# Softplus from Tanh and one logarithm, two norms from one pass, another order of preparation before a Mamba scan

## What was changed

Softplus is computed as max(z, 0) - ln(0.5 + 0.5 tanh(|z|/2)): ScalarE takes Tanh of z/2 straight from PSUM, VectorE makes the magnitude of that and, in a second instruction per tile, max(z, 0) from PSUM; ScalarE takes one Ln in place of Exp and Ln, with a one-element activation ahead of Ln and of Exp, and VectorE subtracts. TensorE's late gate projections wait for max(z, 0) in place of z. The copy of the transposed B moves behind the logarithms. In the first block, the layer norm and the RMS norm behind it both take their factors from one pass of statistics; the normalised rows that the residual needs are written after the flip. VectorE prepares tiles 0 and 1 before the first scan, and tiles 2 and 3 after the first and the second. The diff is cut to its core; declarations of semaphores and of small tiles are left out.

```diff
                 power(2)
-                power(3)
+                for p in range(2):
+                    two = slice(2 * p, 2 * p + 2)
+                    pool.wait_ge(sem["var_ready"], 2 * 3 + 2 * p + 2)
+                    pool.tensor_tensor(rstd_both[:, two], var_both[:, two], minus_half[:, two], ALU.pow)\
+                        .then_inc(sem["rstd_ready"], 1)
+                    pool.tensor_tensor(rstd[:, two], var_eps[:, two], minus_half[:, two], ALU.pow)\
+                        .then_inc(sem["rstd_ready"], 1)
                 for l in range(2):
-                    power(4 + l)
+                    if l == 1:
+                        power(4 + l)
                     for m in range(1, DT):
...
                         conv_silu(m)
-                    load_exp_table()
                     actv.wait_ge(sem["xdbl_ps"], l + 1)
                     rows = DTR + 2 * NS
                     actv.activation(low_rank[0:rows, :], ps[0:rows, 4, :], ACT.Copy).then_inc(sem["low_rank_sb"], 1)
 
                     for m in range(DT):
                         actv.wait_ge(sem["dt_ps"], DT * l + m + 1)
-                        actv.activation(delta[:, m, :], ps[:, m, :], ACT.Identity, bias=b_dt[l][:, m:m + 1])\
-                            .then_inc(sem["z_sb"], 1)
+                        actv.activation(xp[:, m, :], ps[:, m, :], ACT.Tanh, scale=0.5, bias=b_dt_half[l][:, m:m + 1])\
+                            .then_inc(sem["tanh_ready"], 1)
+                    load_table(ACT.Ln, 0)
+                    for m in range(DT):
+                        actv.wait_ge(sem["abs_ready"], DT * l + m + 1)
+                        actv.activation(xp[:, m, :], xp[:, m, :], ACT.Ln, scale=0.5, bias=halves_bias[:, 0:1])\
+                            .then_inc(sem["ln_ready"], 1)
+                    load_table(ACT.Exp, 1)
                     actv.wait_ge(sem["bT_ps"], l + 1)
                     actv.activation(bT.rearrange("p t n -> p (t n)"), ps[:, B_BANK + 1, 0:TT * 2 * NS], ACT.Copy)\
                         .then_inc(sem["bT_sb"], 1)
-                    for m in range(DT):
-                        actv.wait_ge(sem["abs_ready"], DT * l + m + 1)
-                        ins = actv.activation(xp[:, m, :], xp[:, m, :], ACT.Exp, scale=-1.0)
-                    in_order(ins)
-                    for m in range(DT):
-                        actv.activation(xp[:, m, :], xp[:, m, :], ACT.Ln, bias=ones[:, 0:1]).then_inc(sem["ln_ready"], 1)
+
                     def decays(p):
...
             for l in range(2):
+                dve.tensor_scalar(b_dt_half[l][:], b_dt[l], 0.5, None, ALU.mult)
                 in_setup_order(dve.tensor_scalar(decay[l], decay[l], -1.0, None, ALU.mult))
...
 
+                def norm_twice():
+
+                    for p in range(2):
+                        two = slice(2 * p, 2 * p + 2)
+                        for t in (2 * p, 2 * p + 1):
+                            ins = dve.bn_stats(stats[:, t, :], x[:, t, :])
+                        in_order(ins)
+                        for t in (2 * p, 2 * p + 1):
+                            ins = dve.bn_aggr(mean_var[:, t, :], stats[:, t, :])
+                        in_order(ins)
+                        dve.tensor_scalar(var_both[:, two], mean_var[:, two, 1], 1.0 + EPS, EPS * EPS, ALU.mult, ALU.add)\
+                            .then_inc(sem["var_ready"], 1)
+                        dve.tensor_scalar(var_eps[:, two], mean_var[:, two, 1], EPS, None, ALU.add)\
+                            .then_inc(sem["var_ready"], 1)
+                    for t in range(TT):
+                        if t % 2 == 0:
+                            dve.wait_ge(sem["rstd_ready"], 2 * 3 + 2 * (t // 2) + 1)
+                        dve.tensor_scalar(xn[:, t, :], x[:, t, :], mean_var[:, t, 0:1], rstd_both[:, t:t + 1],
+                                          ALU.subtract, ALU.mult).then_inc(sem["xn_ready"], 1)
+
                 def mamba(l):
-                    norm(4 + l, h_res, rms=True, add=None if l == 0 else (2, h_res))
-                    flip_out(5 + l, norm_w[l])
+                    if l == 0:
+                        norm_twice()
+                        flip_out(5, norm_w[0])
+                        for t in range(TT):
+                            if t % 2 == 0:
+                                dve.wait_ge(sem["rstd_ready"], 2 * 3 + 2 * (t // 2) + 2)
+                            dve.tensor_scalar(h_res[:, t, :], x[:, t, :], mean_var[:, t, 0:1], rstd[:, t:t + 1],
+                                              ALU.subtract, ALU.mult).then_inc(sem["xn_ready"], 1)
+                    else:
+                        norm(5, h_res, rms=True, add=(2, h_res))
+                        flip_out(6, norm_w[1])
...
                     for m in range(DT):
-                        dve.wait_ge(sem["z_sb"], DT * l + m + 1)
-                        dve.scalar_tensor_tensor(out=xp[:, m, :], in0=delta[:, m, :], scalar=-1.0, in1=delta[:, m, :],
-                                                 op0=ALU.mult, op1=ALU.max).then_inc(sem["abs_ready"], 1)
-
+                        dve.wait_ge(sem["tanh_ready"], DT * l + m + 1)
+                        dve.scalar_tensor_tensor(out=xp[:, m, :], in0=xp[:, m, :], scalar=-1.0, in1=xp[:, m, :], op0=ALU.mult, op1=ALU.max).then_inc(sem["abs_ready"], 1)
+                        dve.tensor_scalar(delta[:, m, :], ps[:, m, :], b_dt[l][:, m:m + 1], 0.0, ALU.add, ALU.max)\
+                            .then_inc(sem["relu_ready"], 1)
                     for m in range(EARLY_Z, DT):
...
                         dve.wait_ge(sem["xs_ready"], DT * l + s + 1)
-                        dve.scalar_tensor_tensor(out=delta[:, s, :], in0=delta[:, s, :], scalar=0.0, in1=xp[:, s, :],
-                                                 op0=ALU.max, op1=ALU.add).then_inc(sem["delta_ready"], 1)
+                        dve.wait_ge(sem["relu_ready"], DT * l + s + 1)
+                        dve.tensor_tensor(delta[:, s, :], delta[:, s, :], xp[:, s, :], ALU.subtract)\
+                            .then_inc(sem["delta_ready"], 1)
                         dve.wait_ge(sem["delta_ready"], DT * l + s + 1)
...
                     prepare(0)
+                    prepare(1)
                     for p in range(PIECES):
                         if p < DT:
-                            if p == 1:
-                                for m in range(1, DT):
-                                    prepare(m)
+                            if 1 <= p < DT - 1:
+                                prepare(p + 1)
                             inject(p)
...
                 ffn()
-                norm(3, x, dst=h_res)
-                dve.wait_ge(sem["xn_ready"], 4 * 4)
                 mamba(0)
...
                     keep_busy(30 if l == 0 else 14, 0)
-                    flip(5 + l, xn, "xn_ready", 4 * (4 + l) + 1)
+                    flip(5 + l, xn, "xn_ready", (4 * 3, 4 * 5)[l] + 1)
                     pe.wait_ge(sem["flip_sb"], 2 * (5 + l) + 2)
...
                               start=True, stop=True).then_inc(sem["b_first_ps"], 1)
-                    pe.wait_ge(sem["z_sb"], DT * (l + 1))
+                    pe.wait_ge(sem["relu_ready"], DT * (l + 1))
                     for m in range(EARLY_Z, DT):
```

More of the change, by code:

```diff
@@ L81 @@
     in_ps in_sb gate_ready late_z_sb conv5_mid last_tap_ready last_tap_added conv5_done xs_ready xdbl_ps
-    low_rank_sb dt_ps z_sb bT_ps bT_sb b_first_ps abs_ready ln_ready delta_ready du_ready duT_ps duT_sb
+    low_rank_sb dt_ps tanh_ready relu_ready bT_ps bT_sb b_first_ps abs_ready ln_ready delta_ready du_ready duT_ps duT_sb
     c_stored c_even_loaded c_odd_loaded dA_heads dA_ready injected bu_ready bu_ps h_ready hc_ready y_added
@@ L119, in program @@
         magic = sb("magic", [P, 1])
-        scratch = sb("scratch", [P, 1])
+        scratch = sb("scratch", [P, 2])
         minus_half = sb("minus_half", [P, TT])
@@ L186, in program @@
         rstd = sb("rstd", [P, TT])
+        var_both = sb("var_both", [P, TT])
+        rstd_both = sb("rstd_both", [P, TT])
+        halves_bias = sb("halves_bias", [P, 1])
+        b_dt_half = [sb(f"b_dt_half{l}", [P, DT]) for l in range(2)]
         w_e1_f = [side[:].rearrange("p t (e i) -> p (t e) i", i=EH),
@@ L638, in ffn, with load_table @@
                                 .then_inc(sem["q8hT_sb"], 1)
-                def load_exp_table():
-                    actv.activation(scratch[:], ones[:, 0:1], ACT.Exp)
+                def load_table(func, spare):
+                    actv.activation(scratch[:, spare:spare + 1], ones[:, 0:1], func)
                 def mamba(l):
@@ L797, in _ @@
             dve.memset(magic[:], ROUND)
+            dve.memset(halves_bias[:], 0.5)
             in_setup_order(dve.memset(ones[:], 1.0))
```

## The program it belongs to

```python
x = x + _L0_ffn_ref(_layernorm(x), ...)
x = x + _L1_attn_ref(_layernorm(x), ...)      # two Mamba blocks
...
h = x                                          # inside _L1_attn_ref: the normalised rows
for i in range(2):
    h = h + mamba_block(rmsnorm(h, norm_w[i]), ...)
return rmsnorm(h, norm_f_w)

def mamba_block(x, ...):                       # d_inner 512, n 16, dt_rank 64
    xs, res = jnp.split(x @ Wi.T + bi, 2, axis=-1)
    xs = silu(depthwise_conv1d(xs, cw, cb))    # 5 taps
    dlt, B, C = jnp.split(xs @ Wx.T, [dt_rank, dt_rank + n], axis=-1)
    delta = softplus(dlt @ Wdt.T + bdt)
    # scan over time for 16 states: h = exp(delta * A) * h + (delta * xs) * B;  y = sum_n h * C
    y = (selective_scan(xs, delta, -exp(A_log), B, C, D)) * silu(res)
    return y @ Wo.T + bo
```

## The kernel as it stood

| | us |
|---|---|
| median of 3 runs | 2995.53 |
| lowest, highest | 2994.6, 2996.17 |
| profiled execution: its time | 2995.83 |
| profiled execution: its span | 2994.0 |
| TensorE matmul busy in the span | 2621.5 (88%) |
| VectorE busy | 1998.9 (67%) |
| ScalarE busy | 1821.1 (61%) |
| GpSimd busy | 1149.3 (38%) |

### Profiler output for the unedited kernel

How to read it: one execution, slowest core, us unless ns; L and a number is a source line. 1 busy time by engine, 2 the same in 40 slices (tenths; PEclk the granted TensorE clock), 3 DMA queues, 4 the chain that set the end, 5 groups by cost and what they waited for, 6 DMA issues and landing times.

```text
span 2994.0 us, 39785 instructions
## 1 busy us (share of the span) xinstructions
PE 2621.5 (88%) x15074; PEld 1506.8 (50%) x15074; DVE 1998.9 (67%) x2765; ACT 1821.1 (61%) x3535; POOL 1149.3 (38%) x871
## 2 busy tenths in 40 slices
PE   4887989979888798997988879899898877989889
PEld 3653545643565354564356535456336643545633
DVE  5666969754457696975446769697445676968744
ACT  4444959557444495955644459586564446867755
POOL 1101839624210192961411029296141103838613
PEclk9999999999999998999999989899999998989999
DMA  6000101000000010100000001010000000101000
GB/s 183 8 1 15 43 15 43 8 8 1 16 8 1 15 43 15 43 8 8 1 16 8 1 15 43 22 36 8 8 1 9 1 1 22 36 23 42 1 1 8
DMA packets 33339, 58.62 MB, mean 20 GB/s; under 512 B 5607, under 2 KB 23662, under 8 KB 33134
## 3 DMA queue, kind: packets, MB, share of 16 engines
q1 hardware_dynamic: 30958, 53.81, 5.6%
q10 hardware_dynamic: 2176, 2.10, 0.2%
HBM read 53.54 MB, written 2.36 MB: 19 GB/s over the span
## 4 chain that ended last, share of the span: by engine, by line
PE 61%; DVE 19%; ACT 12%; issue 5%; POOL 2%; DMA 0%; SPq 0%; DVEq 0%; ACTq 0%; POOLq 0%
PE ps L1494 15%; PE ps L1537 7%; PE ps L1488 7%; PE ps L1321 5%; ACT region L601 4%; PE ps L1587 4%; PE ps L1251 4%; DVE region L930 4%; PE ps L1335 3%; PE ps L1350 3%; DVE region L1068 2%; PE ps L1243 2%; DVE stats L871 2%; PE ps L1277 1%; DVE region L939 1%
## 5 line engine op out<-in xcount | busy, mean ns | idle before, releaser
L450 POOL TENSOR_TENSOR rstd<-var_eps,minus_half 128x2 f32<-128x2 f32 x72 | 53.4, 741 | 1014.3 <-DVE var_eps L882 887.9
L489 POOL TENSOR_TENSOR region<-region 128x512 f32<-128x512 f32 x256 | 326.5, 1284 | 239.5 <-DVE region L1117 232.3
L695 ACT ACTIVATE region<-region,small 128x510 f32<-128x510 f32 x512 | 368.6, 720 | 42.4 <-DVE region L1117 16.5
L1488 PEld LDWEIGHTS ps<-ident,region 128*128 128x128 f32 x1920 | 246.3, 145 | 290.2 <-issue 222.6
L1321 PE MATMUL ps<-region 128*128 128x256 f32 (+1 forms) x1536 | 374.1, 374 | 9.9 <-ACT region L578 6.2
L601 ACT ACTIVATE region<-ps,region 128x256 f32<-128x256 f32 (+1 forms) x512 | 221.8, 446 | 209.1 <-DVE region L930 209.1
L746 ACT ACTIVATE region<-ps,small 128x1024 f32<-128x1024 f32 x256 | 271.2, 1111 | 118.0 <-PE ps L1537 117.5
L703 ACT ACTIVATE region<-region 128x512 f32<-128x512 f32 x480 | 337.1, 707 | 0.3
L1117 DVE TENSOR_TENSOR_SCAN region<-region,ps 128x512 f32<-128x512 f32 x256 | 312.5, 1221 | 25.2 <-ACT region L695 7.2
L1488 PE MATMUL ps<-ident,region 128*128 128x128 f32 x1920 | 295.1, 278 | 37.8 <-ACT region L703 37.8
L507 POOL TENSOR_TENSOR region<-region 128x512 f32<-128x512 f32 x128 | 162.1, 1266 | 351.4 <-DVE region L1180 351.0
(11 more groups left out here) (252 smaller groups left out, 4934.3 us busy)
## 6 DMA issues: line engine op xcount, KB each, us to landing
region<-c_dram SPq DMA_DIRECT2D x64, 512.0 KB, 3.7
ctx_in<-in_ctx SPq DMA_DIRECT2D x8, 256.0 KB, 3.3
x_in<-in_x SPq DMA_DIRECT2D x8, 256.0 KB, 3.0
w_in<-in_inT SPq DMA_DIRECT2D x2, 1024.0 KB, 8.6
mask_in<-in_mask SPq DMA_DIRECT2D x8, 256.0 KB, 3.6
side<-in_side SPq DMA_DIRECT2D x8, 256.0 KB, 2.9
out<-x ACTq DMA_DIRECT2D x8, 256.0 KB, 2.3
region<-in_w1T SPq DMA_DIRECT2D x1, 1024.0 KB, 6.3
```

The source lines that it names most:

```text
L489: pool.tensor_tensor(h_of[p % HB], h_of[p % HB], c_bc[n // NC % 2][:, n % NC, :], ALU.mult)\
L695: actv.activation(dA[:, p % 2, :].rearrange("p (g t) -> p g t", g=PAIR)[:, :, 1:], delta[:, m, :].rearrange("p (g t) -> p g t", g=PAIR)[:, ...
L1488: ins = pe.transpose(ps[:, BU_BANK + q % 4, of(0, tt)], buT[n % 2][:, tt, m * P:(m + 1) * P], ident[:])
```

## A guess before measuring

The prediction took a serial chain over all engines ahead of each scan, run eight times, as what counts, with ScalarE and VectorE pacing the scan unchanged. 2995.5 - 12.8 (norms) + 6.4 (softplus, order) = 2989 us, range 2980 to 2998.

## Timing with the edit

About level: a run takes 0.31% more time than it did.

| kernel | runs | median us | lowest, highest |
|---|---|---|---|
| before | 12 | 2992.37 | 2982.93, 2996.2 |
| changed | 12 | 3000.18 | 2995.45, 3004.54 |

Changed to before: 1.0031, 95% interval 1.002 to 1.0042. The change makes the kernel slower, by 8 to 9 us. The kernel before took from about 2982 to about 2996 us each time it was measured, mostly near one or the other end, so its median depends on how many executions lay near which. The execution that was profiled took 2995.45 us, the fastest of the twelve, and the one of before 2995.83 us, among its slowest: the two traces are equally long, and where they differ has to be read stage by stage.

What follows compares the result with a forecast made beforehand.

Steps and rivals of the forecast that it cites:

- The norms return 3.2 us a turn, 12.8 in all: First block's norms: flip waits behind 30 fillers, so 1.8 us collected, plus 1.5 us from the clock; four times.
- the clock's 1.5 us: First block's first projections: the shorter gap may keep the granted clock at 1.00 instead of 0.50, worth 1.5 us more.
- The late gate comes 0.5 us later: Before the first scan: the late gate tile waits for four more VectorE instructions, about 0.5 us later.
- ScalarE's quicker chain saves at most the first scan's 0.90 us wait, and the order costs more: First decay some 2 us sooner, scan waited only 0.90; new order delays fourth preparation and scalings, two products slowed.
- Net 0.8 us a block for softplus and order: Softplus and preparation order together: a net cost of about 0.8 us a block, eight times, 6.4 us.
- Sum: everything else stays as it is: Whole kernel: 2995.5 - 12.8 + 6.4 = 2989 us, with no term for other stretches.
- The way to a slower kernel that the forecast named, 3004 us: Clock stays low, norms return 7 us in all; GpSimd holds up both products, 16 us lost; slower given 0.11.

## Afterwards

### Why the prediction was wrong

The forecast was 2989 us, faster by 6 us, as a saving of 12.8 us by the norms and a loss of 6.4 us by softplus and order. It came out at 3000 us, 8 us slower than the kernel before beside it.

**Main cause.** Softplus and the new order, put alone into the kernel before, cost 19.3 us (3005.68 against 2986.35 us; 9 to 23 us by the interval of the ratio), three times the forecast; the norms alone gave back 13.5 us (2972.89 us; 2 to 18 us). In the changed trace the largest part is the late gate, which comes 2.3 us later in a block and not 0.5, 18 us in eight blocks; 1.7 us of the 2.3 are the clock. Both costs lie on one chain. TensorE's late gate projections wait for VectorE's max(z, 0), and TensorE's clock mostly falls behind that wait; VectorE has the gate additions ahead of the preparations; and the new order puts an injection and a scan ahead of the last preparation, which there releases the scalings. With three fillers in the wait the changed kernel took 2991.83 us, with the old order 2973.55 us, with both 2969.78 us, against 3000.18 us for the changed kernel, measured at another time.

- *The norms return 3.2 us a turn, 12.8 in all.* The mechanism held: the flip sat behind the 30 fillers, so of 4 us in VectorE's statistics 2.0 were collected. In the two traces the clock's 1.5 us came in the first turn alone (3.5 us there), since the other turns' first projections had already run at the high clock in the kernel before; the local sum is 9.6 us. In the other two profiled kernels with the old norms (order alone, softplus with order) three and two of the four turns had them at the low clock, and with the new norms none of 20 did: the clock's gain is real, but does not come in every turn.
- *The late gate comes 0.5 us later.* This is the step that failed. The wait and VectorE's extra work are 0.6 us, but TensorE idled 0.55 us and the granted clock fell from 1.00 (2.4 GHz) to a mean of 0.59 over the next 4 us, most of them at 1.2 GHz; the eight passes took 5.40 us in place of 3.70. That is 2.3 us a block in all eight blocks of the changed trace, 18 us. With fillers in the wait it was 0.6 us in all eight. In three kernels without the wait (before, norms alone, order alone) none of the 24 blocks lost its clock there; with the wait and no filler 18 of 24 did, so the wait makes the fall likely and not certain.
- *ScalarE's quicker chain saves at most the first scan's 0.90 us wait, and the order costs more.* Right in kind: with the old order the first scan came 0.87 us sooner after the gate addition. The order then cost 1.25 us a block, and two products overlapped GpSimd's multiplies at 1.64 us each, as forecast. The forecast had the scalings wait for the fourth preparation; with the old order they wait for the second scan instead, by way of a decay on ScalarE, so that the last preparation could come 2.6 us later at a price of 1.25. The Trainium skill (SBUF — State Buffer, "SBUF: two separate sides") says that VectorE and GpSimd share one port pair as an exclusive lock, against a GpSimd operation that reads SBUF also for a VectorE operation with two SBUF inputs. The trace agrees: the product of 0.69 us took 1.64 while GpSimd multiplied, and the scans, which read PSUM too, kept their 1.22 beside a multiply.
- *Net 0.8 us a block for softplus and order.* Between the traces of before and changed it is 2.3 us at the gate and 0.4 from there to the scalings, 2.7 us a block.
- *Sum: everything else stays as it is.* It did not. The second block's first projections fell to the low clock in three turns of the changed trace (+1.5 us each), and untouched stretches were 5.4 us a turn shorter in it than in the trace before. With the old order the clock came back in both places of the second block, and the gain was 26.6 us where the order itself accounts for 10 and these two places for 11.

The way to a slower kernel that the forecast named, 3004 us, came near by its number alone. It had the clock stay low at the first projections, and there it was high; and it had GpSimd hold up both products of each late preparation, where one more product was held up, 0.95 us a block.

What stays open: why the untouched stretches are long or short. Against the trace before they are, over the whole span, 18 to 20 us shorter in five of the seven other traces (changed, softplus with order, norms alone, both with the old order), 6 with the order alone and 2 with the fillers alone. The changed stretches, over four turns, are 19 us longer in the changed kernel and 26 with softplus and order alone, and 5 us shorter with the old order: the local costs are shown, and how much of them a median shows hangs on the rest too. The executions that were not profiled leave only their times.

### What to carry to other kernels

When a wait in front of matmuls moves to a later event, price the clock behind it as well as the wait: 0.55 us of idling mostly cost 1.7 us more, and three filler matmuls avoided it in 15 of 16 blocks. Before a second item is prepared ahead of a first consumer, find the engine that paces the steady stage and what releases it; here that was a scan with the old order and the last preparation with the new one, so the first 1.35 us of delay were free and the rest was paid. Where TensorE's clock is lost and found, compare two profiles by stages over many turns and by parts put in alone, since equal totals of two executions can hide 5 us a turn.

### What the runs showed of the hardware that was not expected

The same instructions took different times in a stage that the change doesn't touch, with the granted clock. A window of TensorE and its timeline at the end of the convolution MLP of the third turn, first of the kernel before, then of the changed kernel (the six fillers, L1238 and L1279, are the same code):

```profile
1728.00:1735.00 7.00, 4.97 (x27) 0.76 0.00 0
```

```profile
1728.92 1.25 PE L1426 MATMUL ps<-w_down,region 128*128 128x256 bf16 x8 [1.11 <-ACT region L636]
1729.95 2.77 PE L1238 MATMUL ps<-w_up,ident_bf 128*128 128x512 bf16 x6
...
1734.50 1.05 PE L1426 MATMUL ps<-w_down,region 128*128 128x256 bf16 x8 [1.12 <-ACT region L636]
```

```profile
1724.50:1731.50 7.00, 4.44 (x39) 1.00 0.00 1
```

```profile
1726.57 1.05 PE L1467 MATMUL ps<-w_down,region 128*128 128x256 bf16 x8 [1.12 <-ACT region L647]
1727.45 1.46 PE L1279 MATMUL ps<-w_up,ident_bf 128*128 128x512 bf16 x6
...
1730.47 1.05 PE L1467 MATMUL ps<-w_down,region 128*128 128x256 bf16 x8 [1.12 <-ACT region L647]
```

From one tile to the next it is 5.58 us at a granted clock of 0.76 and 3.90 us at 1.00.

And turns tend to a few lengths. One instruction that each turn runs once (the mask's conversion), first and last start, in the kernel before, in the changed one, and in the changed one with the old order:

```profile
L1195 DVE TENSOR_SCALAR mask_in<-mask_in x4: 686/686/686, 194.8 to 2417.2; 128x1024 f32<-128x1024 int32 x4
```

```profile
L1238 DVE TENSOR_SCALAR mask_in<-mask_in x4: 685/687/687, 193.1 to 2415.1; 128x1024 f32<-128x1024 int32 x4
```

```profile
L1238 DVE TENSOR_SCALAR mask_in<-mask_in x4: 684/684/687, 193.4 to 2395.1; 128x1024 f32<-128x1024 int32 x4
```

The two starts are three turns apart: on average 740.8, 740.7 and 733.9 us a turn. The changed stretches of these kernels differ by 5.2 us between the first two, and the turns by 0.1 us. The norms alone also showed 733.9 us (195.5 to 2397.1). Why a turn takes these lengths was not settled; what it means is that a local gain or loss of a few microseconds can be swallowed, or paid out double, in stages that nobody touched.
